# First attention: the block mask as contraction rows, the causal mask as a multiplication by DVE on the exponentials, the products two units later with a third probability buffer

## The chip, the cores and the metric

The kernel runs on one core of one Trainium2 chip. The metric is the device time of one execution in microseconds (us), as the median of several executions. Engines are named PE (TensorE, matmuls), DVE (VectorE), ACT (ScalarE), POOL (GpSimd) and SP (SyncE, which here only issues DMAs). PSUM has eight banks, written `bank[0]` to `bank[7]` in the code.

## The reference, cut to what matters

The program is a chain of four blocks with residuals over 32 batches of 512 tokens and 256 channels: a bucketed attention with its MLP, a mixture of experts, a second attention, and a second mixture of experts. Only the first block is touched. Its core is:

```python
# T = 512 tokens, buckets of 64, 16 heads of 16 channels
kp = concat([zeros_like(kb[:, :1]), kb[:, :-1]], axis=1)     # the bucket before
vp = concat([zeros_like(vb[:, :1]), vb[:, :-1]], axis=1)
kc, vc = concat([kp, kb], axis=2), concat([vp, vb], axis=2)  # 128 keys per query
scores = einsum('bnihd,bnjhd->bnhij', qb, kc) * scale
mask = (j < BUCKET) | (j - BUCKET <= i)
scores = where(mask, scores, -inf)
attn = softmax(scores, axis=-1)
ob = einsum('bnhij,bnjhd->bnihd', attn, vc).reshape(B, T, C)
x = x + ob @ w_out + b_out
h2 = _ln(x, ln2_g, ln2_b)
m = gelu(h2 @ w1 + b1) @ w2 + b2
return x + m
```

So a query sees all 64 keys of the bucket before its own (zeros for the first bucket), and in its own bucket those keys that are not later than itself.

## The kernel before

The first block is `phase_local`. It is a software pipeline over the 32 batches. In period i the engines work on five batches at once: stage F (LayerNorm statistics, the transposed input `hT`, the q and k parts `qk`) for batch i+2, stage S (values `v` and the maxima of each query's scores) for batch i+1, stage A (the attention itself) for batch i, stage O (normalised output, out projection `y`, second LayerNorm `h2`, MLP) for batch i-1, and stage C (the router of the first mixture of experts: logits, top two, ranks) for batch i-2. `periods` (L343) writes out the first four and the last six periods and puts the 28 between them into a hardware loop of 14 turns with two periods each. In what follows the first and the second period of a turn are told apart, because their starts differ.

Each period has 49 steps, u = 0 to 48. In steps 0 to 39 (`STEPS`) PE computes one piece of the attention, in steps 40 to 48 the MLP. The order on each engine is written out by the code: each engine's `period` runs over u and issues what belongs to the step. The table `MISC` gives each extra job its step: `("y", 0)` at 12, `("y", 1)` at 14, `("hT", 1)` at 15, `qk` at 18, 20, 22 and 25, the logits at 19, the rank count `"cum"` at 27, `h2T` at 30 and 32. PE, ACT and DVE take the same table, so DVE is free to lag behind PE only as far as the banks between them allow.

A unit of the attention is a "slot" of two steps (20 slots in a period): 128 keys (64 in each fifth slot, `kt` = 4) against up to 192 queries, for four heads, two in each step. In step u = 2 slot + e PE writes scores into `bank[e]` by two matmuls: first `identb` (bf16 identity) times `mask_k`, which puts 0 or -1e30 into the bank (L852), then the product of keys and queries over 97 contraction rows (L854), of which the last row carries the negated maximum. ACT takes the exponential out of the bank into the probability buffer `pr`, which has two halves (L651). In step 2 slot + 3 PE multiplies the probabilities with the values into `bank[4]` (L868), and `pv_done` lets ACT reuse the buffer. After every fifth slot ACT copies `bank[4]` into `oT` (L680), at steps 11, 21, 31 and 41.

Next to it PE writes the scores of batch i+1 into banks 2 and 3 (L879) and DVE reduces them to maxima with `mask_q` (L743 in the kernel before), two instructions and two reads of the accumulator for each of 32 jobs in a period. Before the change DVE has no part in stage A itself. Its other work that matters here: the addition of the out projection to the residual, `y` (L788, at steps 12 and 14), which waits for POOL to have added the bias (L614, `yb_ready`), which in turn waits for the DMA that loads `y`; the low parts of q and k (L768); the top-two chain behind the logits (L187 to L223); the second LayerNorm `h2` (L154 at step 24); the rank chain (L235 to L251, at steps 27 to 29). POOL adds `bf2` to the residual (L620) and the residual to `y` (L622, after `h2`).

## Time and profile before

| | us |
|---|---|
| median of the runs (3, lowest 6507.35, highest 6511.43) | 6507.45 |
| profiled execution, its own time | 6514.27 |
| its span in the profile, first to last instruction | 6512.5 |
| PE busy | 5891.5 (90%) |
| DVE busy | 3737.2 (57%) |
| ACT busy | 2817.2 (43%) |
| POOL busy | 1791.0 (28%) |

The granted TensorE clock was 0.931 of full speed on average over the span. The first block runs in the first 2850 us or so of the span, and the other three blocks in the rest. The profile takes one execution: a line of a timeline gives the start in us from the span's start, the duration, the engine, the line of the kernel, the operation, what it writes and reads, and how often it stands in a row; square brackets give the idle time of the engine before it and what ended it. Matmuls overlap, so the time that one takes is read from start to start. A busy share is an average over stages with different limits.

### The profile page before, as it was taken

The page shows a single profiled execution, that of the slowest core. Times are in us where ns is not written, and L with a number is a line of the kernel's source. Part 1 is how long each engine was busy: PE and PEld are TensorE (multiplying, and loading weights), DVE is VectorE, ACT ScalarE, POOL GpSimd, SP SyncE. Part 2 cuts the span into 40 slices and gives each one's busy share as a digit, 9 for nine tenths or more (in the row PEclk, how much of TensorE's full clock was granted, in tenths as well). Part 3 has the DMA queues.
Part 4 walks back from the last instruction along what each step waited for, and adds up shares of the span by engine and source line. Part 5 has one row for each costly group of instructions (what it writes and reads, how often), then busy time and mean ns, then how long its engine had stood idle before and what let it go on. Part 6 is the DMA issues. An engine that isn't in the chain of part 4 may idle for free. (4 is left out here: it accounts for less than half of the span.)

```text
span 6512.5 us, 116208 instructions
## 1 busy us (share of the span) xinstructions
PE 5891.5 (90%) x34564; PEld 3575.1 (55%) x34564; DVE 3737.2 (57%) x12379; ACT 2817.2 (43%) x5409; POOL 1791.0 (28%) x1622
## 2 busy tenths in 40 slices
PE   4999999999999999987976999999999999999699
PEld 2566666666666666656962344444444444443598
DVE  4455555555555555534434777666767677675354
ACT  1333344433334343332322555555555555555233
POOL 1122222222222222123541222222222222222354
PEclk7899999999999999998987989899989899998799
DMA  8554455545444454304664555555554444442255
GB/s 206 109 102 104 105 107 112 106 102 100 95 91 91 96 99 96 68 20 117 152 115 88 101 100 100 99 101 102 102 100 92 87 85 85 85 85 49 66 109 90
DMA packets 480359, 638.09 MB, mean 98 GB/s; under 512 B 59939, under 2 KB 301881, under 8 KB 479772
## 3 DMA queue, kind: packets, MB, share of 16 engines
q1 hardware_dynamic: 417024, 561.31, 42.6%
q0 software_dynamic: 61760, 68.44, 6.1%
q8 instruction: 339, 5.55, 0.4%
q14 instruction: 212, 1.74, 0.1%
q10 hardware_dynamic: 1024, 1.05, 0.1%
HBM read 342.11 MB, written 320.34 MB: 102 GB/s over the span
## 5 line engine op out<-in xcount | busy, mean ns | idle before, releaser
L1542 DVE TENSOR_REDUCE b_nm<-b_bank 128x1 f32<-128x512 f32 x2048 | 1300.6, 684 | 592.9 <-PE b_bank L1690 586.9
L1465 ACT ACTIVATE b_pr<-b_bank 128x512 f32<-128x512 f32 x2048 | 1115.9, 598 | 570.8 <-PE b_bank L1681 461.7
L743 DVE CUSTOM_DVE_ANT_0 l_bank<-l_bank,l_mask_q 128x192 f32<-128x192 f32 x2048 | 681.8, 386 | 809.1 <-PE l_bank L879 738.4
L1681 PE MATMUL b_bank<-b_QS,b_KS 53*128 53x512 f32 x2048 | 867.7, 507 | 130.4 <-ACT b_pr L1465 99.2
L1690 PE MATMUL b_bank<-b_KS,b_QS 52*128 52x512 f32 x2048 | 885.8, 499 | 99.3 <-DVE b_nm L1542 74.7
L651 ACT ACTIVATE l_pr<-l_bank 128x384 f32<-128x384 f32 (+2 forms) x1280 | 530.5, 424 | 639.1 <-PE l_bank L854 629.5
L1681 PEld LDWEIGHTS b_bank<-b_QS,b_KS 53*128 53x128 f32 x2048 | 346.4, 202 | 704.7 <-issue 359.9
L1617 PE MATMUL b_bank<-b_pr,b_VP 128*32 128x512 f32 x4096 | 629.5, 691 | 0.3
L854 PE MATMUL l_bank<-l_QS,l_KS 97*128 97x384 f32 (+2 forms) x1280 | 525.4, 417 | 0.0
L956 PE MATMUL l_bank<-l_nT,l_w 128*128 128x512 f32 x1024 | 494.6, 606 | 28.8 <-ACT l_mT L639 22.2
L639 ACT ACTIVATE l_parts<-l_bank,l_bf 128x512 f32<-128x512 f32 x256 | 175.9, 687 | 703.9 <-PE l_bank L956 703.9
L889 PE MATMUL l_bank<-l_w,l_parts 128*128 128x256 f32 x2048 | 479.1, 379 | 0.0
L889 PEld LDWEIGHTS l_bank<-l_w,l_parts 128*128 128x128 f32 x2048 | 389.7, 190 | 149.0 <-issue 107.6
L1690 PEld LDWEIGHTS b_bank<-b_KS,b_QS 52*128 52x128 f32 x2048 | 363.7, 199 | 192.0 <-DVE b_nm L1542 156.0
L879 PE MATMUL l_bank<-l_KS,l_QS 96*128 96x192 f32 x2048 | 425.1, 310 | 45.2 <-DVE l_nm L743 22.9
L852 PE MATMUL l_bank<-l_mask_k,l_identb 128*128 128x384 bf16 (+2 forms) x1280 | 389.4, 304 | 57.0 <-ACT l_pr L651 22.0
L287 POOL DMA_INDIRECT d_queue<-b_z,b_idx x256 | 253.2, 989 | 558.4 <-DVE b_idx L251 484.5
L879 PEld LDWEIGHTS l_bank<-l_KS,l_QS 96*128 96x128 f32 x2048 | 324.1, 197 | 145.7 <-issue 80.6
L1246 PE MATMUL e__bank<-e_w2p,e_h 128*128 128x256 f32 x3072 | 384.4, 285 | 0.7 <-DVE e_h L1188 0.7
L1232 PE MATMUL e__bank<-e_xT,e_w1p 128*128 128x512 f32 x1536 | 365.4, 394 | 11.7 <-DVE e_xT L1177 11.7
L1246 PEld LDWEIGHTS e__bank<-e_w2p,e_h 128*128 128x128 f32 x3072 | 372.7, 192 | 1.2 <-DVE e_h L1188 1.1
L1232 PEld LDWEIGHTS e__bank<-e_xT,e_w1p 128*128 128x128 f32 x1536 | 287.8, 190 | 70.0 <-issue 12.5
(229 smaller groups left out, 8939.4 us busy)
## 6 DMA issues: line engine op xcount, KB each, us to landing
l_QS<-d_q_parts SPq DMA_DIRECT2D x384, 128.0 KB, 7.3
l_KS<-d_k_parts SPq DMA_DIRECT2D x384, 128.0 KB, 7.8
b_QS<-d_q_parts SPq DMA_DIRECT2D x384, 128.0 KB, 6.7
b_KS<-d_k_parts SPq DMA_DIRECT2D x384, 128.0 KB, 7.2
e_x<-d_queue SPq DMA_DIRECT2D x64, 520.0 KB, 4.9
d_q_parts<-l_parts SPq DMA_DIRECT2D x64, 512.0 KB, 2.7
d_k_parts<-l_parts SPq DMA_DIRECT2D x64, 512.0 KB, 2.7
d_q_parts<-b_parts SPq DMA_DIRECT2D x64, 512.0 KB, 2.8
```

Of the source, the lines that this page charges most:

```text
L651: A.activation(pr[0:nk, slot % 2, 2 * e:2 * e + 2, 0:nq], bank[e][0:nk, 0:2 * nq].rearrange("p (h q) -> p h q", h=2), ACT.Exp).then_inc(fr ...
L743: ins = V.tensor_tensor_reduce(of_head, of_head, mask_q[:], 1.0, -3e38, ALU.add, ALU.max, nm[:, t, 2 * hp + e:2 * hp + e + 1])
L854: M.matmul(to, KS[p][0:STACK + 1, hp, kt * P:kt * P + nk], QS[p][0:STACK + 1, 2 * hp:2 * hp + 2, q0:q1], start=False, stop=True).then_inc( ...
L879: ins = M.matmul(bank[at][:, e * QW:(e + 1) * QW], QS[p][0:STACK, 2 * hp + e, t * P:(t + 1) * P], KS[p][0:STACK, hp, t * P:t * P + QW], st ...
L889: ins = M.matmul(bank[5 + q][:, t % 2 * C:(t % 2 + 1) * C], G[m % 4][:, t * P:(t + 1) * P], w2[:, m, :], start=m == 0 and t % 2 == 0, stop ...
L1232: ins = M.matmul(bank[k][:], w1[at][:, wp, c, m * P:(m + 1) * P], xT[:, xp, c, :], start=(c, wp, xp) == parts[0], stop=(c, wp, xp) == part ...
L1246: ins = M.matmul(bank[k][:, t % 2 * C:(t % 2 + 1) * C], h[:, hp, m, t * P:(t + 1) * P], w2[at][:, wp, m, :], start=(m, hp, wp) == parts[0] ...
L1465: A.activation(pr[:, slot % 2, 2 * (u % 2) + s, :], bank[k][:], ACT.Exp).then_inc(free[k], 1)
L1542: V.tensor_reduce(nm[:, k % TT, to:to + 1], bank[at][:], AX.X, ALU.max, negate=True).then_inc(free[at], 1)
L1617: ins = M.matmul(outputs[32 * s:32 * s + 32, :], VP[p][:, kt, HG * g + s, :], pr[:, slot % 2, s, :], start=kt == 0, stop=kt == TT - 1)
L1681: M.matmul(bank[k][:], of_parity(KS[p], s, ROWS + 1)[:, hp, kt * P:(kt + 1) * P], of_parity(QS[p], s, ROWS + 1)[:, hp, :], start=True, sto ...
L1690: M.matmul(bank[at][:], of_parity(QS[p], e, ROWS)[:, hp, t * P:(t + 1) * P], of_parity(KS[p], e, ROWS)[:, hp, :], start=True, stop=True).t ...
```

## The change

The mask is applied in two other ways. Which buckets a query sees is expressed by four more contraction rows of the score matmul: keys carry a one in the row of their class (bucket number modulo 4), queries carry 0 or -2^100 there. The score matmul grows from 97 to 101 rows, and the mask matmul and its bf16 identity go away. The causal part inside the 64 x 64 blocks is applied by DVE: `cut_causal` takes min(exponential, 3e38) times a matrix of zeros and ones, in place in `pr`, over the first 128 queries of a slot (64 for `kt` = 0 and for `kt` = 4). DVE does this as the first thing in each even step from 2 to 40, for the slot before, after waiting for both exponentials of that slot. The products of a slot come two steps later than before, at step 2 slot + 5, and wait for `pr_masked` instead of the exponentials. `pr` gets a third part, and ACT may run one slot further ahead of the products. The copies of `oT` move to steps 13, 23, 33 and 43. Setup has two more small DMAs of the classes on POOL's queue and one cast less.

```diff
-            M.matmul(to, identb[0:nk, 0:nk], mask_k[0:nk, m0:m0 + nq].unsqueeze(1).broadcast_to([nk, 2, nq]),
-                     start=True, stop=False)
-            M.matmul(to, KS[p][0:STACK + 1, hp, kt * P:kt * P + nk], QS[p][0:STACK + 1, 2 * hp:2 * hp + 2, q0:q1],
-                     start=False, stop=True).then_inc(full[e], 1)
+            M.matmul(to, KS[p][0:ROWS, hp, kt * P:kt * P + nk], QS[p][0:ROWS, 2 * hp:2 * hp + 2, q0:q1],
+                     start=True, stop=True).then_inc(full[e], 1)
...
+        def cut_causal(i, p, slot):
+
+            q0, q1, m0 = queries_of(slot % NKT)
+            nk, nq = min(P, KPAD - slot % NKT * P), min(q1 - q0, P - m0)
+            for e in range(2):
+                dve.wait_ge(free[e], JA.drained(i, ("st", 2 * slot + e)))
+                apart(dve, S["dve_passed"])
+            buf = (slot + 2 * p) % 3
+            V.scalar_tensor_tensor(pr[0:nk, buf, :, 0:nq], pr[0:nk, buf, :, 0:nq], 3e38,
+                                   causal[0:nk, m0:m0 + nq].unsqueeze(1).broadcast_to([nk, HG, nq]),
+                                   ALU.min, ALU.mult).then_inc(S["pr_masked"], 1)
...
             for u in range(STEPS + FT + 1):
+                if "A" in on_now and u % 2 == 0 and 0 < u <= STEPS:
+                    cut_causal(i, p, u // 2 - 1)
...
-            for e in range(2):
-                pe.wait_ge(free[e], JA.drained(i, ("st", 2 * slot + e)))
+            pe.wait_ge(S["pr_masked"], NG * NKT * i + slot + 1)
...
-                if "A" in on_now and u % 2 == 1 and 0 < u // 2 <= NG * NKT:
-                    products(i, p, u // 2 - 1)
+                if "A" in on_now and u % 2 == 1 and 1 < u // 2 <= NG * NKT + 1:
+                    products(i, p, u // 2 - 2)
...
-                        after(act, S["pv_done"], NG * NKT * i + slot - 1)
+                        after(act, S["pv_done"], NG * NKT * i + slot - 2)
...
-                if u in (11, 21, 31, 41) and "A" in on_now:
+                if u in (13, 23, 33, 43) and "A" in on_now:
...
+            pool.dma_start(KS[p][STACK:ROWS, :, :], a["c_class_k"]).then_inc(S["casts"], 16)
+            pool.dma_start(QS[p][STACK + 1:ROWS, :, :], a["c_class_q"]).then_inc(S["casts"], 16)
...
-    c["c_one"] = np.ones((1, NPAIR, KPAD), f)
+    key_of, query_of = np.arange(KPAD) // BUCKET, np.arange(T) // BUCKET + 1
+    classes = np.arange(CLASSES)
+    own = key_of[None, :] % CLASSES == classes[:, None]
+    c["c_class_k"] = np.concatenate([np.ones((1, NPAIR, KPAD), f), np.broadcast_to(own[:, None, :], (CLASSES, NPAIR, KPAD)).astype(f)])
+    seen = (query_of[None, :] - classes[:, None]) % CLASSES <= 1
+    c["c_class_q"] = np.broadcast_to(np.where(seen, f(0), f(-2.0 ** 100))[:, None, :], (CLASSES, NH, T)).copy()
```

The two places below are in a full period. The first is DVE at steps 24 to 27, before the change. L154 is the second LayerNorm `h2`, L743 (ISA) the maxima with their accumulator reads, L768 the low part of the last `qk` job:

```order
L154 TENSOR_SCALAR l_rows<-l_y,l_mvO,l_rsO 128x256 [waits l_rstdO]
L154 TENSOR_SCALAR l_rows<-l_y,l_mvO,l_rsO 128x256 x3
L743 ISA l_bank,l_nm<-l_bank,l_mask_q 128x192 [waits l_full2]
L743 ISA l_nm 128x1
L743 ISA l_bank,l_nm<-l_bank,l_mask_q 128x192
L743 ISA l_nm 128x1
L768 SCALAR_TENSOR_TENSOR l_parts<-l_bank,l_bqk,l_parts 128x512 [waits l_hi_ready]
L743 ISA l_bank,l_nm<-l_bank,l_mask_q 128x192 [waits l_full3]
L743 ISA l_nm 128x1
L743 ISA l_bank,l_nm<-l_bank,l_mask_q 128x192
L743 ISA l_nm 128x1
```

And the same place after the change, where the maxima have become L762 and the `qk` part L787, while L743 is now the multiplication by the causal matrix:

```order
L743 SCALAR_TENSOR_TENSOR l_pr<-l_pr,l_causal 128x4x128 [waits l_free0,l_free1]
L154 TENSOR_SCALAR l_rows<-l_y,l_mvO,l_rsO 128x256 [waits l_rstdO]
L154 TENSOR_SCALAR l_rows<-l_y,l_mvO,l_rsO 128x256 x3
L762 ISA l_bank,l_nm<-l_bank,l_mask_q 128x192 [waits l_full2]
L762 ISA l_nm 128x1
L762 ISA l_bank,l_nm<-l_bank,l_mask_q 128x192
L762 ISA l_nm 128x1
L787 SCALAR_TENSOR_TENSOR l_parts<-l_bank,l_bqk,l_parts 128x512 [waits l_hi_ready]
L743 SCALAR_TENSOR_TENSOR l_pr<-l_pr,l_causal 128x4x128 [waits l_free0,l_free1]
L762 ISA l_bank,l_nm<-l_bank,l_mask_q 128x192 [waits l_full3]
L762 ISA l_nm 128x1
L762 ISA l_bank,l_nm<-l_bank,l_mask_q 128x192
```

The multiplication for slot 11 now stands ahead of `h2`, and the one for slot 12 between the `qk` part and the next maxima. A further one follows three instructions later, between L238 and L242 of the rank chain, and one behind that chain.

The second place is PE at steps 31 to 33, before the change, with the mask matmul L852, the scores L854, the products L868, the maxima's matmuls L879 and the transposes of `h2` L162:

```order
L852 MATMUL l_bank<-l_mask_k,l_identb 128x256 [waits l_free1]
L854 MATMUL l_bank<-l_QS,l_KS 128x256
L868 MATMUL l_bank<-l_pr,l_VP 32x64 [waits l_free0,l_free1]
L868 MATMUL l_bank<-l_pr,l_VP 32x64 x3
L852 MATMUL l_bank<-l_mask_k,l_identb 128x384 [waits l_free0]
L854 MATMUL l_bank<-l_QS,l_KS 128x384
L879 MATMUL l_bank<-l_KS,l_QS 128x192 [waits l_free3]
L879 MATMUL l_bank<-l_KS,l_QS 128x192
L162 MATMUL l_bank<-l_ident,l_rows 128x128 [waits l_free6,l_h2_ready]
L162 MATMUL l_bank<-l_ident,l_rows 128x128 x3
L852 MATMUL l_bank<-l_mask_k,l_identb 128x384 [waits l_free1]
L854 MATMUL l_bank<-l_QS,l_KS 128x384
```

And after the change, with the scores L871, the products L884 and the maxima's matmuls L895:

```order
L871 MATMUL l_bank<-l_QS,l_KS 128x256 [waits l_free1]
L884 MATMUL l_bank<-l_pr,l_VP 32x192 [waits l_pr_masked]
L884 MATMUL l_bank<-l_pr,l_VP 32x192 x3
L871 MATMUL l_bank<-l_QS,l_KS 128x384 [waits l_free0]
L895 MATMUL l_bank<-l_KS,l_QS 128x192 [waits l_free3]
L895 MATMUL l_bank<-l_KS,l_QS 128x192
L162 MATMUL l_bank<-l_ident,l_rows 128x128 [waits l_free6,l_h2_ready]
L162 MATMUL l_bank<-l_ident,l_rows 128x128 x3
L871 MATMUL l_bank<-l_QS,l_KS 128x384 [waits l_free1]
L884 MATMUL l_bank<-l_pr,l_VP 32x64 [waits l_pr_masked]
L884 MATMUL l_bank<-l_pr,l_VP 32x64 x3
```

The mask matmuls are gone. The products between the scores are those of the slot before the one that stood there (192 columns where 64 stood, 64 at the next odd step), and they wait for DVE's `pr_masked` where they waited for ACT's exponentials.

## Rows read from the trace of the kernel before

**Rows 1.** The page's costliest groups: one row.
```profile
L852 PE MATMUL l_bank<-l_mask_k,l_identb 128*128 128x384 bf16 (+2 forms) x1280 | 389.4, 304 | 57.0 <-ACT l_pr L651 22.0
```
**Rows 2.** Timeline of PE, single mask and score matmuls of one period.
```profile
1246.54 0.27 PE L852 MATMUL l_bank<-l_mask_k,l_identb 128*128 128x256 bf16 x1
...
1246.77 0.60 PE L914 MATMUL l_bank<-l_ident,l_nm 128*8 128x128 f32 x4
...
1251.30 0.34 PE L852 MATMUL l_bank<-l_mask_k,l_identb 128*128 128x384 bf16 x1
...
1251.65 0.60 PE L934 MATMUL l_bank<-l_ident,l_oT 128*128 128x128 f32 x4
...
1256.24 0.24 PE L852 MATMUL l_bank<-l_mask_k,l_identb 64*64 64x128 bf16 x1
1256.41 0.27 PE L854 MATMUL l_bank<-l_QS,l_KS 97*64 97x128 f32 x1
```
**Rows 3.** Windows: us; busy of PE, PEld, DVE, ACT, POOL; clock; DMA share; GB/s.
```profile
1244.36:1267.77 23.41, 22.08 (x171) 16.45 (x170) 15.34 (x65) 9.47 (x21) 6.55 (x9) 1.00 0.83 137
1267.77:1297.16 29.39, 28.28 (x228) 16.69 (x229) 20.94 (x98) 15.68 (x36) 9.81 (x8) 1.00 0.50 135
...
1332.31:1356.06 23.75, 23.70 (x170) 17.58 (x171) 16.73 (x67) 9.47 (x21) 6.56 (x9) 0.93 0.79 136
1356.06:1384.75 28.69, 28.05 (x231) 16.71 (x229) 19.01 (x93) 15.57 (x36) 9.79 (x8) 1.00 0.48 141
```
**Rows 4.** Timelines of POOL, DVE and PE around the first addition to y.
```profile
1264.45 2.36 POOL L614 TENSOR_TENSOR l_y<-l_y,l_bo 128x1024 f32<-128x1024 f32 x1 [9.55 <-DMA l_y<-d_x]
...
1266.94 0.69 DVE L788 TENSOR_TENSOR l_y<-l_bank,l_y 128x512 f32<-128x512 f32 x1 [5.78 <-POOL l_y L614]
...
1267.77 0.63 PE L162 MATMUL l_bank<-l_ident,l_rows 128*128 128x128 f32 x4 [1.34 <-DVE l_y L788]
```
**Rows 5.** Waits of DVE (total, times, longest), windows 1267.70 to 1296.90, 1353.4 to 1384.5.
```profile
DVE l_bank L743 <- PE l_bank L879: 2.9, 3, 2.2
DVE l_parts L768 <- ACT l_parts L673: 2.4, 4, 1.2
DVE l_lg L187 <- PE l_bank L272: 1.2, 1, 1.2
...
DVE l_parts L768 <- ACT l_parts L673: 3.6, 4, 2.4
DVE l_bank L743 <- PE l_bank L879: 3.5, 4, 1.8
```
**Rows 6.** Timeline of DVE, additions with both operands in SBUF.
```profile
2980.41 1.23 DVE L1114 TENSOR_TENSOR e_w1p<-e_w,e_w1p 128x1024 fp32r<-128x1024 f32 x1 [25.36 <-ACT e_w1p L1109]
...
2981.55 1.22 DVE L1114 TENSOR_TENSOR e_w2p<-e_w,e_w2p 128x1024 fp32r<-128x1024 f32 x1
```
**Rows 7.** Timeline of all engines, a small DVE operation beside one of POOL.
```profile
2752.51 2.36 POOL L620 TENSOR_TENSOR l_res<-l_res,l_bf 128x1024 f32<-128x1024 f32 x1
...
2753.68 1.24 DVE L198 TENSOR_TENSOR l_eq<-l_lg,l_m 128x32 f32<-128x32 f32 x1
...
2754.96 0.19 DVE L199 TENSOR_TENSOR l_eq<-l_eq,l_rev 128x32 f32<-128x32 f32 x1
```
**Rows 8.** Timelines of POOL and DVE in the middle of a period.
```profile
1274.07 2.35 POOL L620 TENSOR_TENSOR l_res<-l_res,l_bf 128x1024 f32<-128x1024 f32 x1
...
1283.97 1.38 DVE L154 TENSOR_SCALAR l_rows<-l_y,l_mvO,l_rsO 128x256 f32<-128x256 f32 x4
...
1285.50 2.37 POOL L622 TENSOR_TENSOR l_res<-l_res,l_y 128x1024 f32<-128x1024 f32 x1 [9.08 <-DVE l_rows L154]
...
1286.66 0.75 DVE L768 SCALAR_TENSOR_TENSOR l_parts<-l_bank,l_bqk,l_parts 128x512 fp32r<-128x512 f32 x1 [0.67 <-ACT l_parts L673]
```
**Rows 9.** Timeline of PE, the same eight matmuls in two periods, and a turn's start.
```profile
1247.76 1.91 PE L920 MATMUL l_bank<-l_wqkv,l_hT 128*128 128x256 f32 x8
...
1332.31 0.27 PE L852 MATMUL l_bank<-l_mask_k,l_identb 128*128 128x256 bf16 x1 [1.73 <-issue]
...
1332.84 3.59 PE L920 MATMUL l_bank<-l_wqkv,l_hT 128*128 128x256 f32 x8
```

More of the change, by code:

```diff
@@ L381 @@
 HALF_DMAS = 12
+CLASSES = 4
 NKT, QW = 5, 3 * BUCKET
@@ L432, in phase_local @@
     outputs = bank[4]
-    ident, identb = sb("ident", [P, P]), sb("identb", [P, P], BF16)
-    mask_q, mask_k = sb("mask_q", [P, QW]), sb("mask_k", [P, QW], BF16)
+    ident = sb("ident", [P, P])
+    mask_q, causal = sb("mask_q", [P, QW]), sb("causal", [P, P])
     w = {"tri": sb("tri", [P, P], BF16), "ones": sb("ones", [P, P], BF16),
@@ L499, in _ @@
         sp.wait_ge(S["zero_ready"], 1)
-        sp.wait_ge(S["casts"], 32)
+        sp.wait_ge(S["casts"], 64)
         def row_of_maxima(f, buf, s):
@@ L708, in _ @@
         dve.wait_ge(S["weights"], LOADED)
-        V.tensor_copy(identb[:], ident[:])
         V.tensor_copy(mask_q[:], masks[:, 0, :])
-        V.tensor_copy(mask_k[:], masks[:, 1, :])
+        V.tensor_copy(causal[:], masks[:, 1, 0:P])
         V.tensor_copy(w["tri"][:], trif)
@@ L728, in add_bias @@
             ins.then_inc(free[k], 1)
+        def cut_causal(i, p, slot):
[4 more added lines that the diff above has]
+                apart(dve, S["dve_passed"])
+            buf = (slot + 2 * p) % 3
+            V.scalar_tensor_tensor(pr[0:nk, buf, :, 0:nq], pr[0:nk, buf, :, 0:nq], 3e38,
+                                   causal[0:nk, m0:m0 + nq].unsqueeze(1).broadcast_to([nk, HG, nq]),
+                                   ALU.min, ALU.mult).then_inc(S["pr_masked"], 1)
         def period(i, p, on_now):
@@ L868, in products @@
                 ins = M.matmul(outputs[32 * s:32 * s + 32, q0:q1], VP[p][0:nk, kt, HG * g + s, :],
-                               pr[0:nk, slot % 2, s, 0:nq], start=kt == 0, stop=kt == NKT - 1, skip_group_check=True)
+                               pr[0:nk, (slot + 2 * p) % 3, s, 0:nq], start=kt == 0, stop=kt == NKT - 1, skip_group_check=True)
             ins.then_inc(S["pv_done"], 1)
@@ L1757, in shape_constants @@
     qb, qi = b, j
-    mask_k = np.where((qb == kb + 1) | ((qb == kb) & (kj <= qi)), f(0), none)
-    c = {"c_ident": np.eye(P, dtype=f), "c_masks": np.stack([mask_q, mask_k], 1).astype(f)}
+    causal = ((qb == kb + 1) | ((qb == kb) & (kj <= qi))).astype(f)
+    c = {"c_ident": np.eye(P, dtype=f), "c_masks": np.stack([mask_q, causal], 1).astype(f)}
     c["c_tri"] = (q[:, None] <= q[None, :]).astype(f)
```

10 lines of the change are left out of this document (5 added, 5 removed).

## The prediction

> **What bounds the kernel now.** I read the page's costliest groups first, for what goes away, then windows of two neighbouring periods of the first block, then the timelines and waits inside them. PE is busy 90% of the span, and the page shows the mask matmul as a group of 1280 instructions with 389.4 us busy [rows 1]. That figure is not what it costs, since matmuls overlap. From start to start, mask and scores together take 1246.77 - 1246.54 = 0.23 us at 256 columns and 1251.65 - 1251.30 = 0.35 us at 384 columns [rows 2]. I give half of each to the mask, 0.11 and 0.16 us. At 64 rows the mask takes 1256.41 - 1256.24 = 0.17 us by itself [rows 2].
>
> The windows cut a period at the points where another engine decides [rows 3]. The first stretch (23.41 and 23.75 us) ends where DVE has added the out projection to `y`, step 15. The second (29.39 and 28.69 us) reaches to about step 39. The rest, MLP mostly, holds neither mask nor causal work, and I leave it as it is. In the second stretch PE is busy for 28.28 of 29.39 us, so PE bounds it now. But DVE is busy there for 20.94 us in the second period of a turn and 19.01 us in the first, so it has only 8.5 and 9.7 us left. This stretch decides the case.
>
> At the end of the first stretch, in the second period of a turn, PE has waited 1.34 us for DVE's addition to `y`, which waited 5.78 us for POOL's bias addition, which waited 9.55 us for the DMA of `y` [rows 4]. This DMA stands behind the twelve of `stack_half` on SP's queue, all started at the period's beginning. The change touches none of that.
>
> **What the change removes.** In each period 8 score steps have 256 columns (`kt` = 0), 24 have 384 and 8 have 64 rows: 8 x 0.11 + 24 x 0.16 + 8 x 0.17 = 0.9 + 3.8 + 1.4 = 6.1 us of PE. Steps 0 to 15 hold 16 of the 40, so 2.4 us fall into the first stretch and 3.7 us into the second. The contraction growing from 97 to 101 rows adds no column and is costed at nothing: mask matmuls with 128 rows and score matmuls with 97 of the same columns fill the 0.23 and 0.35 us together with no sign that rows cost time, and I have no row that would price them apart.
>
> **First stretch.** In the second period of a turn its end is set by the DMA of `y`, so the 2.4 us turn into waiting at step 15: gain 0. In the first period PE comes late out of the loop's start: it stood 1.73 us, and its first eight matmuls of form L920 took 3.59 us at the lower clock level where the same eight take 1.91 us [rows 9]. PE is never idle there (23.70 of 23.75 us [rows 3]), so its end is PE's. But the six multiplications that DVE now does before step 12 stand ahead of the drains of `n`, which PE waits for before `nT` and `y`. I credit 0.3 of the 2.4 us and keep 0 and 2.4 as bounds.
>
> **What DVE gets.** A multiplication has 4 x 128 = 512 elements per partition (256 for `kt` = 0 and 4), two operands in SBUF. The nearest rows are additions of 1024 elements with two SBUF operands: 2981.55 - 2980.41 = 1.14 us from start to start [rows 6], of which I take the first half to hold the fixed part: 0.61 us for 512, 0.34 us for 256. The upper end is the same operation with its input in PSUM, 0.75 us for 512 elements [rows 8]; the lower end is half of 1.14, 0.57 us. In the second stretch fall the multiplications 6 to 17, 8 of 512 and 4 of 256: 8 x 0.61 + 4 x 0.34 = 6.2 us. The windows say DVE then works 20.94 + 6.2 = 27.2 us in the second and 19.01 + 6.2 = 25.3 us in the first period of a turn, while PE would need 29.39 - 3.7 = 25.7 and 28.69 - 3.7 = 25.0 us. So the bound changes from PE to DVE in the second stretch.
>
> **What DVE's idle time cannot take.** DVE waits for the logits 1.2 us at a point where everything it has to do ahead is done, and of its waits for ACT before the `qk` parts (2.4 us in four [rows 5]) I keep 0.9 us as not fillable, together 2.1 us. The waits for PE's maxima (2.9 and 3.5 us [rows 5]) can be filled.
>
> **What POOL adds.** A DVE operation with two SBUF operands, started while POOL's addition L620 ran from 2752.51 for 2.36 us, took 1.24 us instead of the 0.19 us of its like: it ended when POOL did [rows 7]. The multiplications are of that kind. By the Trainium skill ("SBUF — State Buffer", section "Who interferes with whom") a DVE instruction with two SBUF inputs contends with a GpSimd instruction that reads SBUF, and whichever is first keeps the shared port for its whole length; by that rule POOL would also be held by DVE. The trace agrees in the first half, with 1.24 against 0.19 us, and no row shows the second.
>
> `h2` starts at 1283.97 and takes 1.3 us, POOL's L622 follows at 1285.50 and lasts 2.37 us until 1287.87 [rows 8]. As the two orders show, the multiplication for slot 12 stands behind two maxima and the last `qk` part after `h2`, some 0.6 + 0.67 us after it, so it comes 1.3 us before POOL is done: held 1.3 us. The multiplication for slot 8 and the top-two chain lie at 1274 to 1277, beside L620 (1274.07, 2.35 us [rows 8]); there I charge 0.5 us in the second period of a turn and 0.2 us in the first.
>
> **Second stretch summed.** Second period: 20.94 + 6.2 + 2.1 + 1.3 + 0.5 = 31.1 us against 29.39, with the rounding of my step by step walk +1.8 us. First period: 19.01 + 6.2 + 2.1 + 1.3 + 0.2 = 28.8 against 28.69, +0.1 us, which the 0.3 us from the first stretch would cancel; since the products behind a late multiplication also delay ACT's `oT` copy and the next exponentials, I leave it at +0.1 for the whole period. That lag is visible in the order: at step 33 PE waits for the multiplication that stands behind the rank chain, and `pr` allows less than three steps of lag behind PE where before only the maxima's banks set it.
>
> PE's wait at step 15 in the second period grows from 1.34 to 3.7 us. A wait of 1.73 us was followed by 1.7 us lost at the lower clock [rows 9], one of 1.34 us by none (granted 1.00 in the stretch behind [rows 3]). I charge half, 0.8 us: the second period is +2.6 us.
>
> **The sum.** 14 x 2.6 + 14 x 0.1 = 36.4 + 1.4 = 38 us. The four periods outside the loop that hold attention but not all stages have less DVE work, and I credit them about half of 6.1 us each, -11. Setup gains a DMA of few bytes and loses a cast, +1. Together +28 us. The profiled execution took 6514.3 us, of which 6512.5 us are the span; with the change it becomes 6542 us. The median of the runs is 6.8 us lower, so the forecast in medians is 6507.5 + 28 = 6535 us.
>
> The bounds of the unknown: the multiplication at 0.75 instead of 0.61 us costs 8 x 0.14 x 28 = +31 us more; at 0.57, -9 us. The step 15 clock term from 0 to 1.7 us is -11 to +13 us. The holds by POOL from 0 to double are -46 to +46 us (1.8 and 1.5 us by 14 each).
>
> **Rivals.** First, no hold and DVE still the bound: if multiplications and POOL pass each other, the second stretch is 29.2 and 27.4 us, -0.1 and -1.3 us, and 14 x -1.4 - 11 = -31 us. With the waits for ACT filled down to 0.2 us it is -0.8 and -2.0 us, and 14 x -2.8 - 11 = -50 us. The middle is -41 us, 6467 us. For it speaks that DVE has 8.5 us free; against it the 1.24 us row. Chance 0.20.
>
> Second, PE's saving arrives: DVE follows PE without being late, because its lag is covered by the third buffer, and POOL's start in the first stretch moves with PE. Then 3.7 us in each second stretch and 2.4 us in each first period are gained: 28 x 3.7 + 14 x 2.4 = 137 us, with all 6.1 x 32 = 195 us as the end: 6370 us, end 6312. For it speaks that PE is 96% busy in the stretch; against it that DVE's work, 27.2 us, is longer than the 25.7 us that PE needs. Chance 0.09.
>
> Third, the multiplications race with L620 as well and lose: the one for slot 8 stands some 0.7 us from POOL's start at 1274.07. If POOL is first it is held up to 2.35 us, the `qk` part behind it comes late, and PE, idle for longer, falls to the lower clock again after it. Half of that in the first kind of period and all of it with a bit of the clock in the second, +1.1 and +2.6 us, make 14 x 3.7 = 52 us more, 6587 us. Decided by whether the multiplication starts before or after POOL. For it speaks the small margin; against it that PE runs ahead by then. Chance 0.16.
>
> The rest, 0.1, is a balance at nothing: gain and loss within 13 us of before.
>
> **How the numbers follow.** Forecast 0.45 (6515 to 6560), first rival 0.20, second 0.09, third 0.16, balance 0.10. What a measurement of this kernel tells from no change is about 0.2%, 13 us. Faster takes the second rival and most of the first, 0.27; same takes the balance and the nearest edges of its neighbours, 0.14; slower the forecast without its lower edge and the third rival, 0.59. The range of 6455 to 6605 us leaves out the second rival and the far end of the third; the forecast's own range is 6515 to 6560.
>
> **What would show it.** In the profile after, L743 with `pr` has about 0.6 us from start to start at 512 elements and 0.34 at 256. In the second stretch DVE is over 90% busy, and PE waits for L743 ahead of its products (L884), most at steps 27 to 35; PE's idle time in the second stretch of a second period is near 31.2 - 24.6 = 6.6 us where it was 1.1. The multiplication behind `h2` is longer than its like by over 1 us and ends with L622. PE's wait before step 15 in the second period is near 3.7 us and the clock behind it falls below 1.00. The wrong steps would show thus: if the multiplications beside POOL are as short as the others, the first rival holds; if PE hardly waits for L743 and the stretch is 25 to 26 us, the second; if the first stretch's end moves with PE's work, the `y` chain was not what sets it. The forecast is wrong as a whole if the period shortens.

## The result: 2.7% slower, and the profile after

The changed kernel took 6691.02 us (median of 4 runs, 6676.47 to 6704.28) against 6507.4 us before. The ratio is 1.0273, with a 95% interval of 1.0255 to 1.0291. The forecast was 6535 us in a range of 6455 to 6605 us: the direction was right, the size was not. Against 28 us expected stand 184 us.

The profiled execution of the changed kernel took 6704.28 us. Its page, first the busy times, then the granted clock in 40 slices, then three groups (line, engine, operation, count, busy us and mean ns, idle time before):

```profile
span 6702.5 us, 115960 instructions
...
PE 5912.9 (88%) x33284; PEld 3576.5 (53%) x33284; DVE 4090.1 (61%) x13018; ACT 2815.9 (42%) x5409; POOL 1844.1 (28%) x1624
...
PEclk7988889998999999988996999989888988989799
...
L871 PE MATMUL l_bank<-l_QS,l_KS 101*128 101x384 f32 (+2 forms) x1280 | 570.3, 465 | 58.9 <-ACT l_pr L657 21.5
...
L884 PE MATMUL l_bank<-l_pr,l_VP 128*32 128x192 f32 (+2 forms) x5120 | 350.8, 350 | 116.4 <-DVE l_pr L743 92.4
...
L743 DVE SCALAR_TENSOR_TENSOR l_pr<-l_pr,l_causal 128x512 f32<-128x512 f32 (+2 forms) x640 | 406.7, 640 | 39.2 <-DVE l_slot L238 10.2
```

The mask matmuls of [rows 1] are gone, 1280 instructions of 34564. Yet PE is busy for 21 us more than before (5912.9 against 5891.5). That is the line to stop at. It says that what is left runs slower, and the clock says why. The two windows below cover the first block, from its start to its last instruction, first of the kernel before and then of the changed one (us; busy PE, PEld, DVE, ACT, POOL; granted clock; DMA share; GB/s):

```profile
0.00:2955.05 2955.05, 2721.51 (x17216) 1811.38 (x17216) 1559.86 (x7248) 1099.24 (x2209) 660.22 (x674) 0.97 0.48 100
```

```profile
0.00:3122.28 3122.28, 2727.66 (x15936) 1805.60 (x15936) 1909.91 (x7887) 1098.81 (x2209) 713.42 (x676) 0.90 0.48 95
```

167 of the 190 us between the two spans lie in the first block. There PE is busy for 6 us more (2727.66 against 2721.51), although 32 periods lost 6.1 us of its work each, 195 us by the forecast's price, and it stands idle for 395 instead of 234 us, 161 us more. So the same work took PE some 201 us longer, and 201 + 161 - 195 gives the 167 us. The other blocks are the same code. Over all profiles of this study they took 3541 to 3586 us, without a pattern that follows the change. So below the end of the first block in the profile stands beside each median; it is less moved by what the other blocks do.

One period of the changed kernel, the first of a turn, in four windows: steps 0 to 15, 16 to 27, 28 to 38, and 39 to the end (columns as above). Behind it the same steps of the kernel before:

```profile
1225.33:1249.14 23.81, 21.25 (x151) 16.19 (x151) 18.55 (x72) 9.38 (x21) 7.86 (x9) 0.93 0.83 135
1249.14:1267.57 18.43, 17.12 (x127) 9.92 (x125) 15.94 (x61) 9.19 (x21) 4.27 (x4) 1.00 0.41 144
1267.57:1279.70 12.13, 9.39 (x74) 6.07 (x70) 10.29 (x43) 5.86 (x14) 5.33 (x4) 0.72 0.75 123
1279.70:1314.18 34.48, 33.48 (x158) 22.56 (x158) 13.33 (x72) 9.73 (x14) 5.11 (x6) 1.00 0.26 50
```

```profile
1159.14:1182.95 23.81, 22.78 (x175) 16.84 (x176) 16.74 (x68) 9.47 (x21) 6.55 (x9) 1.00 0.78 136
1182.95:1201.86 18.91, 18.71 (x139) 10.79 (x137) 12.90 (x56) 9.40 (x21) 5.99 (x4) 1.00 0.42 140
1201.86:1210.51 8.65, 8.21 (x80) 5.18 (x79) 5.54 (x35) 5.70 (x14) 3.16 (x5) 1.00 0.60 153
1210.51:1244.39 33.88, 33.15 (x152) 22.66 (x151) 12.12 (x69) 9.61 (x14) 4.75 (x5) 1.00 0.31 56
```

Of what PE lost its work in steps 0 to 27, nothing came off in the first window and 0.5 us in the second. Steps 28 to 38 grew from 8.65 to 12.13 us. In the mean over the 28 full periods the period grew from 86.3 to 90.95 us in the first of a turn and from 87.5 to 94.1 us in the second, and in 21 of the 28 the lower clock reaches into step 39 and the MLP behind it, which together grew by 1.7 and 2.2 us.

What happens at step 28, in the timeline of that period (columns as in [rows 7], several engines):

```profile
1265.76 1.38 DVE L154 TENSOR_SCALAR l_rows<-l_y,l_mvO,l_rsO 128x256 f32<-128x256 f32 x4
...
1267.29 2.34 POOL L627 TENSOR_TENSOR l_res<-l_res,l_y 128x1024 f32<-128x1024 f32 x1 [9.61 <-DVE l_rows L154]
...
1268.31 1.87 DVE L743 SCALAR_TENSOR_TENSOR l_pr<-l_pr,l_causal 128x512 f32<-128x512 f32 x1
...
1270.33 0.87 PE L884 MATMUL l_bank<-l_pr,l_VP 128*32 128x192 f32 x8 [2.24 <-DVE l_pr L743]
...
1271.53 0.69 DVE L743 SCALAR_TENSOR_TENSOR l_pr<-l_pr,l_causal 128x512 f32<-128x512 f32 x1 [0.35 <-DVE l_slot L238]
...
1273.07 0.87 PE L884 MATMUL l_bank<-l_pr,l_VP 128*32 128x192 f32 x8
...
1274.73 1.05 PE L162 MATMUL l_bank<-l_ident,l_rows 128*128 128x128 f32 x4
...
1278.74 0.53 PE L884 MATMUL l_bank<-l_pr,l_VP 128*32 128x192 f32 x8
```

Read it from the top. `h2` is done at 1267.1, POOL starts its addition at 1267.29 and ends at 1269.63. The multiplication for slot 12 is issued at 1268.31 and takes 1.87 us instead of 0.69. PE stands 2.24 us for it. Then the products take 0.87 us where the same eight take 0.53 us later: PE came out of its wait at the lower of its two clock levels, 1.2 instead of 2.4 GHz, and stayed there for some 6 us. In all 28 full periods PE waits at step 29 (2.0 us in the mean), and in all 28 it then runs at the lower level. From step 28 to the end of the period it spends 12.1 us there on average. In the kernel before one period of 28 has any such time.

### The profile page after: what moved, and what is told of

Its sections match the earlier page's. It is cut to its first block and busy times, and to the rows that moved or that the text cites. A ratio compares the mean times of both kernels' runs of the same rounds, so it can differ in the third digit from the quotient of the medians.

```text
span 6702.5 us, 115960 instructions
## 1 busy us (share of the span) xinstructions
PE 5912.9 (88%) x33284; PEld 3576.5 (53%) x33284; DVE 4090.1 (61%) x13018; ACT 2815.9 (42%) x5409; POOL 1844.1 (28%) x1624
## 3 DMA queue, kind: packets, MB, share of 16 engines
q14 instruction: 229, 1.87, 0.1%
q10 hardware_dynamic: 1024, 1.05, 0.1%
## 5 line engine op out<-in xcount | busy, mean ns | idle before, releaser
L762 DVE CUSTOM_DVE_ANT_0 l_bank<-l_bank,l_mask_q 128x192 f32<-128x192 f32 x2048 | 682.8, 384 | 742.7 <-PE l_bank L895 680.6
L871 PE MATMUL l_bank<-l_QS,l_KS 101*128 101x384 f32 (+2 forms) x1280 | 570.3, 465 | 58.9 <-ACT l_pr L657 21.5
L972 PE MATMUL l_bank<-l_nT,l_w 128*128 128x512 f32 x1024 | 513.3, 625 | 22.7 <-ACT l_mT L644 12.8
L895 PE MATMUL l_bank<-l_KS,l_QS 96*128 96x192 f32 x2048 | 456.4, 328 | 49.1 <-DVE l_nm L762 25.7
L884 PE MATMUL l_bank<-l_pr,l_VP 128*32 128x192 f32 (+2 forms) x5120 | 350.8, 350 | 116.4 <-DVE l_pr L743 92.4
L895 PEld LDWEIGHTS l_bank<-l_KS,l_QS 96*128 96x128 f32 x2048 | 355.1, 216 | 162.9 <-issue 94.7
L743 DVE SCALAR_TENSOR_TENSOR l_pr<-l_pr,l_causal 128x512 f32<-128x512 f32 (+2 forms) x640 | 406.7, 640 | 39.2 <-DVE l_slot L238 10.2
```

Of the source, the lines that this page charges most:

```text
L762: ins = V.tensor_tensor_reduce(of_head, of_head, mask_q[:], 1.0, -3e38, ALU.add, ALU.max, nm[:, t, 2 * hp + e:2 * hp + e + 1])
L871: M.matmul(to, KS[p][0:ROWS, hp, kt * P:kt * P + nk], QS[p][0:ROWS, 2 * hp:2 * hp + 2, q0:q1], start=True, stop=True).then_inc(full[e], 1)
L895: ins = M.matmul(bank[at][:, e * QW:(e + 1) * QW], QS[p][0:STACK, 2 * hp + e, t * P:(t + 1) * P], KS[p][0:STACK, hp, t * P:t * P + QW], st ...
```

## The experiments

Times are medians with the ratio to the kernel before in the same job (its medians were 6507 to 6517 us). "Block" is the end of the first block in the profile.

| kernel | us | ratio (95%) | block |
|---|---|---|---|
| before | 6507.4 | | 2955 |
| changed | 6691.0 | 1.0273 (1.0255 to 1.0291) | 3122 |
| e1 POOL's addition late | 6659.0 | 1.0241 (1.0199 to 1.0283) | 3100 |
| e2 no multiplications | 6508.8 | 1.0002 (0.9988 to 1.0016) | 2926 |
| e3 multiplications from slot 6 | 6713.7 | 1.0305 (1.0263 to 1.0347) | 3163 |
| e4 filler x11 | 6687.0 | 1.0285 (1.0255 to 1.0315) | 3131 |
| e5 rank chain late | 6702.9 | 1.0276 (1.0258 to 1.0295) | 3134 |
| e6 both late | 6573.3 | 1.0084 (1.0059 to 1.0109) | 2997 |
| e7 both late, y first | 6501.6 | 0.9966 (0.9944 to 0.9989) | 2928 |
| e8 before, narrow mask | 6518.6 | 1.0000 (0.9986 to 1.0013) | 2950 |
| e9 before, y first | 6485.8 | 0.9960 (0.9940 to 0.9980) | 2925 |
| e10 before, wait at step 29 | 6653.9 | 1.0236 (1.0205 to 1.0267) | 3108 |
| e11 filler x41 | 6673.8 | 1.0248 (1.0222 to 1.0273) | 3123 |
| e12 changed, mask matmul kept | 6618.2 | 1.0161 (1.0138 to 1.0185) | 3064 |
| e13 e7, mask matmul kept | 6531.3 | 1.0027 (1.0015 to 1.0039) | 2976 |
| e14 narrow mask, y first | 6475.7 | 0.9944 (0.9925 to 0.9963) | 2927 |

For comparison, who PE waited for in the changed kernel in the window from 300 to 2700 us, most of the first block (total us, times, longest). The waits for `l_rows` stand at step 9, those of L950 and most of "issue", which names no engine, at step 5:

```profile
PE l_bank L884 <- DVE l_pr L743: 79.8, 79, 2.2
PE l_bank L162 <- DVE l_rows L800: 30.2, 26, 1.3
...
PE l_bank L884 <- issue: 17.0, 24, 1.7
...
PE l_bank L162 <- DVE l_y L807: 12.3, 9, 1.7
PE l_bank L950 <- DVE l_VP L731: 11.5, 24, 0.5
```

**e1, the hold by POOL.** Line numbers below are shifted by three where POOL's part grew (L746 is the multiplication, L887 the products).

```diff
-                V.tensor_tensor(res[:], res[:], y[:], ALU.add).then_inc(S["res_ready"], 1)
             if "C" in on_now:
                 send_rows(nc, pool, z, b, d, S, i - 2)
+            if "O" in on_now:
+                pool.wait_ge(S["h2_ready"], i)
+                if "A" in on_now:
+                    pool.wait_ge(S["pr_masked"], NG * NKT * (i + 1))
+                V.tensor_tensor(res[:], res[:], y[:], ALU.add).then_inc(S["res_ready"], 1)
```

> The changed kernel, but POOL adds the residual to y (2.3 us) only after the last multiplication of the period, behind the rows it sends. Theory (hold and clock): in every full period the multiplication of slot 12 is held by this addition (1.88 us instead of 0.69), PE then waits about 2 us at step 29 and runs some 12 to 15 us of each period at the lower clock level. Without the hold both go: 4 to 6 us per period over 30 periods, so 6510 to 6570 us, slot 12's multiplication at 0.7 us. Rival (load): DVE simply has too much to do, the wait moves to the next product and the time stays over 6640 us.

The hold is gone: the multiplication for slot 12 takes 0.68 us. But the time fell by some 30 us only, and the interval of its ratio overlaps that of the changed kernel. In the profile the block is 22 us shorter. The waits of PE for the multiplications, same window:

```profile
PE l_bank L887 <- DVE l_pr L746: 73.2, 101, 1.3
```

It is 73.2 us in 101 waits instead of 79.8 us in 79. The longest fell from 2.2 to 1.3 us, and a new wait of 1.0 us in each period stands at step 33, for the multiplication behind the rank chain. So "one hold" is not the cause, and the rival took most of it here.

**e5 and e6, the rank chain alone and both.** The table is changed, and DVE's chain follows it.

```diff
-            (25, ("qk", 3), "F"), (27, "cum", "C"), (30, ("h2T", 0), "O"), (32, ("h2T", 1), "O"), (39, ("mT", 0), "S")]
+            (25, ("qk", 3), "F"), (30, ("h2T", 0), "O"), (32, ("h2T", 1), "O"), (38, "cum", "C"), (39, ("mT", 0), "S")]
```

> The changed kernel with the rank count and its DVE chain (3.2 us) moved from steps 27 to 29 to steps 38 to 40. Theory (two causes at one place: POOL's hold of slot 12's multiplication and the rank chain, each hidden behind the other, and the lower clock behind the wait of PE): the hold still makes PE wait about 2 us at step 29, so the time falls little, 6640 to 6690 us. Rival (the rank chain alone is what makes DVE late, and the hold is nothing): the wait goes with it, 6520 to 6580 us.

> Both moved: rank chain to steps 38 to 40 and POOL's addition behind the last multiplication. Theory (two causes at one place): PE's waits at steps 29 to 33 fall from 2.5 us below 0.7 us per period, the clock stays up in steps 28 to 40 and in the MLP, 5 us per period are saved against the changed kernel: 6510 to 6570 us. Rival (DVE's total load in steps 16 to 40 is too much wherever its pieces stand): the wait turns up elsewhere, over 6620 us.

Alone, the rank chain's place gained nothing (1.0276 against 1.0273). The wait at step 29 stayed near 2 us as expected, but at 6702.9 us the time is above my band of 6640 to 6690. With both, the time fell from 6691 to 6573 us. The waits of PE in the changed kernel with both moved:

```profile
PE l_bank L887 <- DVE l_pr L746: 48.5, 73, 1.0
PE l_bank L162 <- DVE l_rows L803: 31.3, 28, 1.3
```

Separately some 30 us and nothing, together 118 us: the hold and the rank chain load the same few steps, and with either one left PE still came to stand there and the clock still fell. PE ran at the lower level after step 28 in 28 of 28 periods of the changed kernel, in 27 of e1, in 25 of e5, and in 5 of e6. The waits at steps 28 to 33 did not fall below 0.7 us as I had expected (0.7 to 0.75 us at step 29 alone), and the median ended 3 us above my band.

**e10, the price of one wait.** The kernel before with one added wait for DVE's `idx_ready` at step 29, no work added.

```diff
+            if slot == 13 and not (isinstance(i, int) and i < 2):
+                apart(pe, S["pe_passed"])
+                pe.wait_ge(S["idx_ready"], i - 1)
```

> The kernel before, with one wait added: at step 29 PE waits, ahead of the products of slot 13, for the end of DVE's rank chain, some 2.5 to 3 us later in the trace of before. No work is added. It prices one such wait in a kernel that is otherwise bound by PE. Theory (a wait of 2 us costs itself and the lower clock behind it, 10 us or so at half rate): 6 to 8 us per period, 180 to 230 us more, 6690 to 6740 us. Rival (only the wait itself costs): 30 x 2.5 to 3 us, 6585 to 6600 us.

PE's timeline around the wait, and the window of steps 28 to 38 (8.65 us before):

```profile
1257.83 0.87 PE L871 MATMUL l_bank<-l_pr,l_VP 128*32 128x192 f32 x8 [3.16 <-DVE l_idx L251]
...
1259.40 1.05 PE L162 MATMUL l_bank<-l_ident,l_rows 128*128 128x128 f32 x4
```

```profile
1254.01:1268.05 14.04, 10.88 (x79) 7.11 (x78) 5.72 (x35) 5.91 (x14) 7.36 (x9) 0.76 0.86 150
```

A wait of 3.16 us made the ten steps 5.4 us longer, since PE was then busy 10.88 instead of 8.21 us for the same instructions. Over all periods one wait of 3.15 us cost 4.6 and 5.5 us, together some 150 us (ratio 1.0236): 1.5 to 1.75 times itself. That is between my two cases. Here the lower level lasted 5.2 us after each wait, in 28 of 28 periods. In the changed kernel a shorter wait was followed by 12.1 us of it. What keeps it low there is open: PE's further waits for DVE are short, 0.2 us in the mean at step 31 and under 0.1 us at step 33.

**e4 and e11, PE kept busy in the wait.** The score matmul of step 29 was made 11 and 41 times.

```diff
-            M.matmul(to, KS[p][0:ROWS, hp, kt * P:kt * P + nk], QS[p][0:ROWS, 2 * hp:2 * hp + 2, q0:q1],
-                     start=True, stop=True).then_inc(full[e], 1)
+            for again in range(41 if u == 29 else 1):
+                ins = M.matmul(to, KS[p][0:ROWS, hp, kt * P:kt * P + nk], QS[p][0:ROWS, 2 * hp:2 * hp + 2, q0:q1],
+                               start=True, stop=True)
+            ins.then_inc(full[e], 1)
```

> The changed kernel with the score matmul of step 29 made eleven times instead of once, some 2 us of matmuls where PE would wait for slot 12's multiplication. Theory (the clock): PE does not stand still, the clock stays at its upper level there, and the 6 us or so at the lower level behind step 29 go: 2 to 4 us saved per period, 6570 to 6640 us. Rival (the clock is not tied to that wait): PE's work is added or makes no difference, 6680 to 6750 us.

> The changed kernel with the score matmul of step 29 made 41 times. Ten more had filled only 0.7 us of the wait of 2.1 us in each period, so forty more fill it wholly. Theory (the wait makes the clock fall): no wait of PE at step 29, the lower clock behind it becomes rare, the period is 2 to 4 us shorter: 6570 to 6640 us. Rival (the clock falls for another reason, or the later waits at steps 31 to 33 do it alone): 6670 to 6720 us.

Ten more filled only 0.5 to 0.7 us of the wait, too little to test anything, though the time lies in the rival's band. Forty more filled the wait at step 29. In the period shown, steps 28 to 38 and the rest are

```profile
1266.67:1279.07 12.40, 10.51 (x113) 7.54 (x111) 10.38 (x43) 5.99 (x14) 5.60 (x4) 0.85 0.77 122
1279.07:1315.70 36.63, 36.16 (x160) 23.64 (x158) 13.15 (x71) 9.68 (x14) 5.09 (x6) 0.91 0.26 47
```

The clock stayed at 1.00 in steps 28 to 31 in all periods, where the changed kernel had 0.80 and 0.82 in the mean, and fell later, behind a wait that had grown to 1.3 us at step 33, in 23 of the 28 periods: from step 36 on it was about as low as there. The ratio, 1.0248, is a little under that of the changed kernel, and the intervals overlap. So without the wait at 29 the clock does not fall there, but behind the next wait it does. As a test of the total it came out for the rival.

**e2, no multiplications.** What is PE's saving worth by itself?

```diff
-                if "A" in on_now and u % 2 == 0 and 0 < u <= STEPS:
-                    cut_causal(i, p, u // 2 - 1)
...
-            pe.wait_ge(S["pr_masked"], NG * NKT * i + slot + 1)
+            for e in range(2):
+                pe.wait_ge(free[e], JA.drained(i, ("st", 2 * slot + e)))
```

> The changed kernel without DVE's multiplications: the causal mask is left out, products stay two units later and wait for the exponentials. It tells what PE's saving of 6.1 us per period is worth where DVE does nothing for it. Theory: the second stretch becomes 3.7 us shorter in all periods, the first only in the first period of a turn, where y's DMA does not decide: 6330 to 6400 us. Rival (the later products or the third buffer cost time by themselves): not below 6480 us.

The theory missed by over 100 us: 6508.8 us, no change against before, with 29 us less in the block's profile. The rival's number holds, but the trace names another reason than the later products. The block's 29 us are all that shows of the 195 us that PE no longer has to do. In the second period of a turn nothing was gained (87.5 to 88.1 us). PE's timeline there, and its longest waits in the window from 300 to 2700 us:

```profile
1257.38 1.08 PE L162 MATMUL l_bank<-l_ident,l_rows 128*128 128x128 f32 x4 [3.10 <-DVE l_y L805]
```

```profile
PE l_bank L162 <- DVE l_y L805: 52.0, 21, 3.3
PE l_bank L869 <- ACT l_pr L657: 30.9, 56, 0.6
PE l_bank L949 <- DVE l_VP L731: 21.2, 27, 1.7
```

PE is ahead of `y` and stands 3.1 us at step 15, where it stood 1.34 us [rows 4], and comes out of it at the lower clock (L162 in 1.08 instead of 0.63 us). In the first period of a turn 2.75 of the 6.1 us arrived. There PE waits 1.2 us at step 5 for DVE's drain of `v`, 0.7 us at step 9 for `l_rows` and 0.6 us at step 15, though DVE has no multiplication to do: PE has become early for them.

**e3, multiplications only from slot 6.** Less work for DVE in the first stretch.

```diff
-                if "A" in on_now and u % 2 == 0 and 0 < u <= STEPS:
+                if "A" in on_now and u % 2 == 0 and 12 < u <= STEPS:
...
-            pe.wait_ge(S["pr_masked"], NG * NKT * i + slot + 1)
+            if slot < 6:
+                for e in range(2):
+                    pe.wait_ge(free[e], JA.drained(i, ("st", 2 * slot + e)))
+            else:
+                pe.wait_ge(S["pr_masked"], (NG * NKT - 6) * i + slot - 5)
```

> The changed kernel without the multiplications of slots 0 to 5, which fall into the first stretch (the causal mask is left out for them; their products wait for the exponentials). Theory: PE's waits at steps 5 and 9 (together 2 to 2.5 us a period) and the lower clock behind them go, but in the second period of a turn the DMA of y takes it back: 1 to 3 us per period, 6600 to 6660 us. Rival (only the hold in the second stretch costs): within 10 us of the changed kernel, 6681 to 6701 us.

It is no faster than the changed kernel, and its block is 41 us longer in the profile; the intervals of the ratios overlap. Neither of my bands held it. PE's waits in the same window:

```profile
PE l_bank L888 <- DVE l_pr L743: 58.4, 51, 1.9
PE l_bank L162 <- DVE l_y L807: 45.1, 18, 3.6
```

The waits for the multiplications fell by 21 us and the ones for `y` rose by 33 us, each up to 3.6 us long. My theory had the DMA of `y` take the gain back, but left out the clock behind that wait: in the second period of a turn PE waits 3.1 us at step 15, and then runs 6.4 us of steps 16 to 27 at the lower level where the changed kernel has 2.7 us. The waits at steps 5 and 9 did not go either, 1.7 and 1.1 us together in the two kinds of period.

**e12, the mask matmul kept.** PE has its 6.1 us per period back (it adds zeros), and DVE its multiplications.

```diff
+            nought = hT[0:nk, 0, 0:32].bitcast(BF16).unsqueeze(1).broadcast_to([nk, 2 * nq // 64, 64])
+            M.matmul(bank[e][0:nk, 0:2 * nq].rearrange("p (r c) -> p r c", c=64), w["ones"][0:nk, 0:nk], nought,
+                     start=True, stop=False)
...
-                     start=True, stop=True).then_inc(full[e], 1)
+                     start=False, stop=True).then_inc(full[e], 1)
```

(The first columns of `hT` are zeros.)

> The changed kernel with the mask matmul kept on PE (it adds zeros), so PE has its 6.1 us per period back and DVE its multiplications. Theory (what bounds is DVE's lag, PE's 6.1 us only fill its waits): not more than 15 us slower than the changed kernel, possibly faster since PE waits less: 6640 to 6705 us. Rival (PE's saving was realised and is only covered by a larger loss): 6.1 x 28 = 170 us slower, 6800 to 6860 us.

It is 73 us faster than the changed kernel, beyond what even my theory had allowed. Windows from 300 to 2700 us of the changed kernel and of this one:

```profile
300.00:2700.00 2400.00, 2180.34 (x12922) 1445.99 (x12922) 1528.42 (x6379) 889.67 (x1791) 573.41 (x541) 0.91 0.49 94
```

```profile
300.00:2700.00 2400.00, 2244.24 (x14345) 1492.92 (x14344) 1567.03 (x6555) 922.74 (x1846) 600.00 (x562) 0.98 0.50 97
```

With the work back, the granted clock is 0.98 instead of 0.91. PE's longest wait for a multiplication is 1.3 us instead of 2.2. The work that was removed had filled part of the time in which DVE was late, and that is the smaller part of the gain. In the two kinds of period PE stands 2.5 and 2.9 us less, and its other work takes it 4.8 and 6.3 us less, against 6.1 us more to do. It runs at the lower level for 3.7 and 2.4 us of a period instead of 15.4 and 16.1.

**e7 and e13, `y` first, without and with the mask matmul.** SP loads `y` ahead of `stack_half`.

```diff
+            if "O" in on_now:
...
+                after(sp, S["res_ready"], i - 1)
...
+                sp.dma_start(y[:], rows(d["x2"], i - 1)).then_inc(S["y_in"], 16)
             if "S" in on_now:
...
                 stack_half(sp, QS[1 - p], KS[1 - p], 1, bounce, stacked[1], BUCKET)
...
-                sp.dma_start(y[:], rows(d["x2"], i - 1)).then_inc(S["y_in"], 16)
```

> As the one with both moved, and SP loads y ahead of the twelve transfers of stack_half instead of behind them. Theory: POOL's bias addition and DVE's addition to y are no longer late for steps 12 to 15, which gives 1 to 2 us in each second period of a turn and a few more by the clock: 15 to 50 us less than with both moved alone. Rival (y's transfer does not decide; DVE comes late to step 15 by its own work): within 10 us of it.

> The one with rank chain and addition moved and y first, with the mask matmul kept on PE (it adds zeros). Theory (PE's saving pays only where nothing else holds PE up; there remain waits of DVE at steps 5, 9 and 29): about half of the 6.1 us is worth something, so it is 40 to 110 us slower than without, 6540 to 6610 us. Rival (less work on PE always brings more waits and the lower clock, as in the changed kernel): it is as fast or faster, 6430 to 6505 us.

e7 is at 0.9966, 72 us under e6, more than expected: the waits at steps 15 and 16 are gone, and the second period is 86.25 instead of 88.5 us. With the mask matmul kept it is 30 us slower, 1.0027. By the ratios it is 0.6%, 40 us. So once these late places are cleared, the sign of PE's saving turns to what one would expect, but 30 to 40 us of a possible 170 us arrive. The time of 6531 us is just below my band of 6540 to 6610 and above the rival's.

**e8, e9 and e14, without DVE.** The mask matmul over the causal columns alone, the load of `y` alone, and both.

```diff
-            M.matmul(to, identb[0:nk, 0:nk], mask_k[0:nk, m0:m0 + nq].unsqueeze(1).broadcast_to([nk, 2, nq]),
+            nc_ = min(nq, P - m0)
+            M.matmul(to, KS[p][0:ROWS, hp, kt * P:kt * P + nk], QS[p][0:ROWS, 2 * hp:2 * hp + 2, q0:q1],
                      start=True, stop=False)
-            M.matmul(to, KS[p][0:STACK + 1, hp, kt * P:kt * P + nk], QS[p][0:STACK + 1, 2 * hp:2 * hp + 2, q0:q1],
+            M.matmul(to[:, :, 0:nc_], identb[0:nk, 0:nk], mask_k[0:nk, m0:m0 + nc_].unsqueeze(1).broadcast_to([nk, 2, nc_]),
                      start=False, stop=True).then_inc(full[e], 1)
```

> The kernel before with the block mask by contraction rows and with the mask matmul made only over the 128 (or 64) queries that the causal part touches, after the scores; no work for DVE, two probability buffers, products where they were. PE loses 24 x 0.05 + 8 x 0.05 = 1.6 us per period. Theory (PE is not alone the bound: without the multiplications the kernel was as fast as before with 6.1 us less): the local part gains 0 to 1 us per period, 6480 to 6510 us. Rival (PE is the bound and every us counts): 1.6 us x 32 = 51 us, 6457 us.

> The kernel before, nothing but y's load moved ahead of the twelve transfers of stack_half. Theory: PE's wait at steps 15 and 16 in each second period of a turn (0.97 + 0.45 us on average) goes and nothing else changes, since PE bounds the rest: 14 x 1.4 = 20 us, 6485 to 6500 us. Rival (the halves of q and k that now come 3 us later are missed at step 20, or the gain is taken back): within 8 us of before.

> The kernel before with the narrow mask matmul, class rows and y first, no work for DVE. Theory (with y early PE is the bound in both kinds of period): 0.5 to 1.2 us per period below the one with y first alone, 15 to 35 us, 6450 to 6475 us. Rival (PE's saving is given back to other waits): within 8 us of it, 6478 to 6494 us.

e8 gained nothing (1.0000), a shade above my band. e9 gained 0.4%, as expected: the change is one DMA's place in a queue, and the wait at step 15 is gone. e14, at 6475.7 us and 0.9944 (0.9925 to 0.9963), is the fastest kernel of the study and beats both given ones, by 0.6% and 3.2%. It misses my band of 6450 to 6475 by a hair, and whether it beats e9 is not settled: the intervals overlap, and the blocks end at 2927 and 2925 us. The same holds for e7 against e9 (0.9966 and 0.9960, blocks 2928 and 2925 us). So with `y` first in both, and the change's late places moved, these runs show no gain from the change.

## Why the forecast was too small

**Right.** The multiplication takes 0.61 us from start to start (1265.15 to 1265.76 in the changed kernel's trace), as taken from [rows 6]. The multiplication behind `h2` is held in every period, 1.88 instead of 0.69 us in the mean, 1.2 us where 1.3 was forecast, and the trace shows it end 0.55 us after POOL's addition. By the Trainium skill ("SBUF — State Buffer", section "Who interferes with whom") a DVE instruction with two SBUF inputs contends with a GpSimd instruction that reads SBUF, and the order of issue decides which of them blocks the other. The trace agrees: POOL was first, and took its usual 2.34 us. The multiplication for slot 8 did not lose its race with L620 (0.69 us in the mean).

**The step that failed: the clock.** Taken apart for a full period, with the 6.1 us for the removed matmuls kept as forecast, since no trace gives them by themselves:

| us per period | first of a turn: forecast | measured | second: forecast | measured |
|---|---|---|---|---|
| mask matmuls removed | -6.1 | -6.1 | -6.1 | -6.1 |
| PE stands idle longer | +6.2 | +5.1 | +7.9 | +5.2 |
| PE takes longer for what is left | 0 | +5.7 | +0.8 | +7.5 |
| period | +0.1 | +4.65 | +2.6 | +6.6 |

The idle time was forecast large enough. The sum had one term for the clock, 0.8 us in the second period of a turn, for a wait at step 15. I worked PE's idle time in the second stretch out to 6.6 us, most of it at steps 27 to 35, and priced it as time alone. Measured, PE ran at the lower level for 15.4 and 16.1 us of a period where it had been 2.2 and 0.5 us. The work that is left took it 5.7 and 7.5 us longer per period: about as much as the whole saving of 6.1 us, and 185 us over the 28 periods. Matmuls that are all at the lower level take 0.87 against 0.53 us and 1.05 against 0.60 us for the same work. By the Trainium skill ("TensorE: Matmul & The Clock Gate", section "HAM oscillation — how this bites in real kernels") the penalty of a throttled stretch is half its duration. That would be 6.6 and 7.8 us here, and the rows come near it with 5.7 and 7.5 us. [Rows 9] had shown such a loss: 1.73 us of standing, 1.7 us lost behind it. I had applied it to one wait and not to the larger idle time of the stretch behind.

**Misread beside it.** The wait at step 15, on which the one clock term stood, did not grow from 1.34 to 3.7 us. It is 0.9 us in the mean of the second periods, as before. PE stands at steps 5 and 9 instead, 2.7 and 2.6 us together, where before it had no such waits. Only a part of this is the work of the multiplications ahead of the drains of `v` and `n`: without any (e2) 1.9 and 1.0 us remain, since PE comes earlier. The bound of the second stretch moved to DVE only in part. It lasts 30.9 and 32.4 us in the two kinds of period, DVE is busy for 84 and 83% of it, not over 90%, and PE stands 4.0 us in the second kind where 6.6 was forecast. The four periods outside the loop were credited 11 us and cost about 10. The terms of the second stretch add up to +1.7 us, not +1.8. The bounds that I gave for the unknown reach 6625 us together, which my range cut at 6605; 6691 us lies above both. What remains of the 184 us, some 20 us, lies outside the block and within what its profiles scatter by.

**The rivals.** The first (no hold, 0.20) is refuted by the 1.88 us in every period. The one in which PE's saving arrives (0.09) was wrong in the premise. e2 shows that even with no multiplications at all the saving of 6.1 us is worth nothing in the median (0.9988 to 1.0016) and 29 us in the block's profile, since PE meets `y`, the drains of `v` and the exponentials earlier. The third rival, "+52 us by a lost race and the clock", had the right second half and the wrong place.

**What stays open.** The table says where the time went, not what each cause would give back alone: where PE waits for DVE anyway, part of a higher clock would turn into waiting. e11 held the clock up at one place and the next wait took it down. Why the lower level lasts 12.1 us behind a wait of 2 us in the changed kernel and 5.2 us behind 3.15 us in e10 is not shown. e1 and e12 bear on it. Both have waits for a multiplication of 0.7 to 1.1 us at step 29 and of 0.7 to 1.0 us at step 33, and the level fell after step 28 in 27 of 28 periods of e1 and in 6 of e12, which has the mask matmuls between them. No run varies that alone, since e1 also has POOL's addition elsewhere. No run has the later products and the third buffer alone; e2, which has both and no multiplications, is no slower than before. My own expectations in e2 and e3 still counted on PE's and DVE's work as if it were paid for one by one, and both missed by that.

## What to carry to other kernels

Taking work off the busiest engine pays only if what it waits for next is early enough. Look for that first, in the order of the steps and with each resource that starts at a fixed time, and price a new wait on PE with the clock behind it: here one of 3.15 us cost 1.5 to 1.75 times itself (e10). If an engine gets new work in the steps where it has a chain already, move the chain or the neighbour's transfer first (e6, e7), and try both moves together: one alone may show little or nothing (e1, e5). A matmul that fills a wait can be free, and removing it can cost (e12).

## What was not expected of the hardware

More work made PE faster: 1280 matmuls that add zeros took the time down by 73 us (1.0273 to 1.0161) and the granted clock between 300 and 2700 us, most of the first block, up from 0.91 to 0.98. And a wait is not paid once: one of 3.16 us in a kernel that is otherwise dense lengthened the period by 4.6 to 5.5 us (e10).
